# A fused four-layer stack on one core: three-part sums, exclusive backward scans and a quantiser factor without a power in the first feed-forward stage

### Which function is being tuned?

```python
def bi_wkv(r, k, v, w, u, time_emb):          # k is v here
    tf = sigmoid(sum(time_emb, -1))[:, None, None]
    decay = exp(-exp(w)) * (0.5 + 0.5 * tf)
    ek = exp(minimum(k, 30)); ekv = ek * v
    # forward and backward: a = a * decay + ekv_t ; b = b * decay + ek_t
    euk = exp(minimum(u + k, 30))
    num = nf + nb - ekv + euk * v
    den = df + db - ek + euk
    return sigmoid(r) * (num / maximum(den, 1e-8)) * (0.8 + 0.2 * tf)

def L0_ffn(x, w_gate, w_up, w_down):          # bitlinear = three-level weights, int8 activations
    def activation_quant(x):                  # x after rmsnorm(x) = x * rsqrt(mean(x*x) + 1e-6)
        scale = 127.0 / clip(max(abs(x), -1), 1e-5)
        return clip(round(x * scale), -128, 127) / scale
    gate = silu(bitlinear(x, w_gate)); up = bitlinear(x, w_up)
    return bitlinear(gate * up, w_down)
```

### Which lines change?

- The backward scan is exclusive: it adds first and then multiplies, from the element one further on (ek and ekv have a zero column behind them). The part "minus ek" falls away, so TensorE adds three parts; late_ratio loses its subtraction.
- The factor of the time embedding sits in a scaled unit matrix (identt) for the numerators, where it had been four passes over sigmoid(x) and a factor in rt1_of.
- The floor of 1e-8 is no longer a pass of VectorE (but for n = 3): ScalarE reads the denominator from PSUM, takes ln, a Relu with an offset, and exp; the Newton step reads PSUM with the floor in it.
- The factor that quantises is 127/max of the values before the norm, and needs no power; the factors that undo it (fx) still do and are formed later.
- The orders of work on VectorE, ScalarE and TensorE are changed to suit, and eight matmuls that keep TensorE busy come ahead of the first sums.

```diff
+LN_FLOOR = 18.420680743952367
 
...
+                act.wait_ge(s["den_ps"], n + 1)
+                for h in range(2):
+                    ins = sc.activation(r0[n][:, h * 512:(h + 1) * 512], ps[4 * (n % 2) + h][:], ACT.Ln, bias=magic[:, 2:3])
+                link(ins)
+                link(sc.activation(r0[n], r0[n], ACT.Relu, bias=magic[:, 3:4]))
+                sc.activation(r0[n], r0[n], ACT.Exp, bias=magic[:, 3:4], scale=-1.0).then_inc(s["r0_ready"], 1)
...
+            def invert_last():
+                act.wait_ge(s["n3_taken"], 2)
+                link(sc.activation(r0[3], dc[1], ACT.Ln))
+                sc.activation(r0[3], r0[3], ACT.Exp, scale=-1.0).then_inc(s["r0_ready"], 1)
...
+            act.wait_ge(s["tf2_ready"], 2)
+            for b in range(B):
+                ins = sc.activation(identt[:, b], identf[:], ACT.Copy, scale=tf[:, 0, b:b + 1])
+            ins.then_inc(s["identt_ready"], 1)
...
             ins.then_inc(s["wabs"], 1)
+            invert(0)
             act.wait_ge(s["ld_x"], 16)
-            link(sc.activation(y0t, x[:], ACT.Sigmoid))
-            act.wait_ge(s["tf2_ready"], 2)
-            for b in range(B):
-                yb = y0t[:, 2 * b:2 * b + 2]
-                sc.activation(yb, yb, ACT.Copy, scale=tf[:, 0, b:b + 1]).then_inc(s["sx_ready"], 1)
+            sc.activation(y0t, x[:], ACT.Sigmoid).then_inc(s["sx_ready"], 1)
             sc.preload_act_table_set("natural_log_exp_and_others")
-            invert(0)
+            invert(1)
+            euk(2)
             act.wait_ge(s["wscale_ready"], 1)
             ternary(0)
             decay_of(2)
-            invert(1)
-            euk(2)
             ternary(1)
-            euk(3)
 
             act.wait_ge(s["y0_ready"], KC)
             for i in range(T):
                 sc.activation(squares0[i], y0t[:, i], ACT.Square, accum_out=ss[:, i:i + 1]).then_inc(s["stat_sq"], 1)
-            ternary(2)
             act.wait_ge(s["scale_ready"], 1)
             for i in range(T):
                 sc.activation(y0t[:, i], y0t[:, i], ACT.Identity, bias=magic[:, 0:1],
                               scale=kq[:, i:i + 1]).then_inc(s["q_magic"], 1)
+            euk(3)
             invert(2)
             sc.preload_act_table(ACT.Silu)
+            act.wait_ge(s["fx_ready"], 1)
 
             def silu(i):
                 for h in range(2):
@@ -555,6 +567,8 @@
                 if p >= 1:
                     offset(a - 2)
                 silu(b)
+                if p == 0:
+                    ternary(2)
                 if p >= 1:
                     offset(b - 2)
                 square(a)
@@ -567,7 +581,7 @@
                     evict(b - 2)
                 if p == 1:
                     decay_of(3)
-            invert(3)
+            invert_last()
             for i in (T - 2, T - 1):
                 offset(i)
...
                 if back is not False:
-                    ve.tensor_tensor_scan(bwd[:, ::-1], decay0[n][:, NT:0:-1], src[:, ::-1], 0.0,
-                                          ALU.mult, ALU.add).then_inc(s["swept"], 1)
+                    ahead = (ek_pad if of_den else ekv_pad)[:, k, NT:0:-1]
+                    ve.tensor_tensor_scan(bwd[:, ::-1], ahead, decay0[n][:, NT:0:-1], 0.0,
+                                          ALU.add, ALU.mult).then_inc(s["swept"], 1)
...
-            def floor_ps(n):
-                dve.wait_ge(s["den_ps"], n + 1)
-                for h in range(2):
-                    ins = ve.tensor_scalar(dc[n % 2][:, h * 512:(h + 1) * 512], ps[4 * (n % 2) + h][:], 1e-8, None, ALU.max)
-                ins.then_inc(s["dc_ready"], 1)
-                dve.wait_ge(s["dc_ready"], n + 1)
-
             def newton(n):
                 dve.wait_ge(s["r0_ready"], n + 1)
                 d = dc[n % 2]
-                link(ve.tensor_tensor(d, d, r0[n], ALU.mult))
+                for h in range(2):
+                    c = slice(h * 512, (h + 1) * 512)
+                    ins = ve.scalar_tensor_tensor(d[:, c], ps[4 * (n % 2) + h][:], 1e-8, r0[n][:, c], ALU.max, ALU.mult)
+                ins.then_inc(s["dc_ready"], 1)
+
+            def newton_end(n):
+                dve.wait_ge(s["dc_ready"], n + 1)
+                d = dc[n % 2]
                 link(ve.scalar_tensor_tensor(d, d, 2.0, r0[n], ALU.subtract, ALU.mult))
+
+            def newton_last():
+                dve.wait_ge(s["r0_ready"], 4)
+                link(ve.tensor_tensor(dc[1], dc[1], r0[3], ALU.mult))
+                link(ve.scalar_tensor_tensor(dc[1], dc[1], 2.0, r0[3], ALU.subtract, ALU.mult))
...
-            def rt1_of(n, b, src):
+            def rt1_of(n, h, bank):
                 c = slice((n % KC) * P, (n % KC + 1) * P)
-                return ve.scalar_tensor_tensor(rt1[:, 2 * b:2 * b + 2, c], dc[n % 2][:, b * 256:(b + 1) * 256].rearrange("p (t c) -> p t c", t=2),
-                                               tf[:, 0, b:b + 1], src.rearrange("p (t c) -> p t c", t=2), ALU.mult, ALU.mult)
+                return ve.tensor_tensor(rt1[:, 4 * h:4 * h + 4, c], dc[n % 2][:, h * 512:(h + 1) * 512].rearrange("p (t c) -> p t c", t=4),
+                                        bank[:].rearrange("p (t c) -> p t c", t=4), ALU.mult)
...
+                link(ve.tensor_tensor_scan(nb[:, ::-1], ekv_pad[:, k, NT:0:-1], decay[:, NT:0:-1], 0.0, ALU.add, ALU.mult))
                 dve.wait_ge(s["euk_ready"], n + 1)
-                link(ve.tensor_tensor(gk, gk, ek[:, k], ALU.subtract))
...
             make_ekv(1)
+            make_gv(1)
             dve.wait_ge(s["wabs_sum"], 1)
             link(ve.tensor_scalar(wmean, ps[7][:, 0:3], 1.0 / (C * H0), 1e-5, ALU.mult, ALU.max))
             ve.reciprocal(wscale, wmean).then_inc(s["wscale_ready"], 1)
-            floor_ps(0)
-            make_gv(1)
+            clamp(2)
             sweep(1, False)
             newton(0)
+            newton_end(0)
             y0_of(0)
-            floor_ps(1)
-            clamp(2)
-            clamp(3)
-            sweep(2, True, back=False)
             newton(1)
+            newton_end(1)
             y0_of(1)
             dve.wait_ge(s["y0_ready"], KC)
             for h in range(2):
                 ve.tensor_reduce(amax[:, 4 * h:4 * h + 4], y0t[:, 4 * h:4 * h + 4], AX.X, ALU.max,
                                  apply_absolute_value=True).then_inc(s["stat_max"], 1)
+
+            def int_scale(c):
+                link(ve.tensor_scalar(kq[:, c], amax[:, c], 1e-8, 1.0 / 127.0, ALU.max, ALU.mult))
+                return ve.reciprocal(kq[:, c], kq[:, c])
+
+            def norm_max_of(c):
+                link(ve.tensor_tensor(ax[:, c], amax[:, c], r_[:, c], ALU.mult))
+                link(ve.tensor_scalar(ax[:, c], ax[:, c], 1e-5, None, ALU.max))
+
+            def down_scale(p):
+                c = slice(2 * p, 2 * p + 2)
+                dve.wait_ge(s["rms2_pow"], p + 1)
+                norm_max_of(c)
+                link(ve.tensor_scalar(fx[:, 1, c], ax[:, c], 1.0 / 127.0, wmean[:, 2:3], ALU.mult, ALU.mult))
+
+            dve.wait_ge(s["stat_max"], 2)
+            int_scale(slice(0, T)).then_inc(s["scale_ready"], 1)
+            clamp(3)
+            sweep(2, True, back=False)
             dve.wait_ge(s["stat_sq"], T)
             ve.tensor_scalar(ss, ss, 1.0 / C, 1e-6, ALU.mult, ALU.add).then_inc(s["stat_tok"], 1)
             sweep(2, True, back=True)
-            dve.wait_ge(s["stat_max"], 2)
-            dve.wait_ge(s["pow_ready"], 1)
-
-            def int8_scale(c, m_in):
-
-                link(ve.tensor_tensor(ax[:, c], amax[:, c], r_[:, c], ALU.mult))
-                link(ve.tensor_scalar(ax[:, c], ax[:, c], 1e-5, None, ALU.max))
-                ve.tensor_scalar(fx[:, 1, c], ax[:, c], 1.0 / 127.0, wmean[:, m_in:m_in + 1], ALU.mult, ALU.mult)
-                link(ve.reciprocal(kq[:, c], ax[:, c]))
-                link(ve.tensor_scalar(kq[:, c], kq[:, c], 127.0, None, ALU.mult))
 
...
-            int8_scale(slice(0, T), 1)
-            ve.tensor_scalar(fx[:, 0], ax[:], 1.0 / 127.0, wmean[:, 0:1], ALU.mult, ALU.mult)
-            ve.tensor_tensor(kq[:], kq[:], r_[:], ALU.mult).then_inc(s["scale_ready"], 1)
-            floor_ps(2)
...
+                rt1_of(3, h, ps[3 if h == 0 else 6]).then_inc(s["n3_taken"], 1)
+
             q0T_of(0)
             q0T_of(1)
             q0T_of(2)
             q0T_of(3)
+            dve.wait_ge(s["pow_ready"], 1)
+            norm_max_of(slice(0, T))
+            ve.tensor_scalar(fx[:, 0], ax[:], 1.0 / 127.0, wmean[:, 0:1], ALU.mult, ALU.mult)
+            ve.tensor_scalar(fx[:, 1], ax[:], 1.0 / 127.0, wmean[:, 1:2], ALU.mult, ALU.mult).then_inc(s["fx_ready"], 1)
             make_gv(2)
+            sweep(2, False, back=False)
+            dve.wait_ge(s["fx_ready"], 1)
             dve.wait_ge(s["ld_x"], 16)
             for p in range(T // 2):
                 a, b = 2 * p, 2 * p + 1
                 c = slice(a, a + 2)
                 gate_z(a)
                 if p == 0:
```

(117 more changed lines are left out.)

2 lines of the change are left out of this document (1 added, 1 removed).

### Where does the old version spend its time?

The page is one execution under the profiler, slowest core; times in us unless marked ns, Lnnn a source line. Parts: engine busy times, 40 slices in busy tenths (PEclk is TensorE's granted clock), DMA queues, the critical chain, the costliest instruction groups (busy, mean ns, idle before and its releaser), DMA issues.

```text
span 421.6 us, 7295 instructions
## 1 busy us (share of the span) xinstructions
PE 376.2 (89%) x2609; PEld 322.3 (76%) x2609; DVE 344.4 (82%) x509; ACT 286.4 (68%) x506; POOL 95.1 (23%) x103
## 2 busy tenths in 40 slices
PE   2999577869887789999999999999999998999885
PEld 2998555649764469999999999999987687887543
DVE  4999878999875999999999980399703688799986
ACT  5996986886965278767576767666643345688873
POOL 4000121100030233353533322256641000000000
PEclk9999979999998989999999999999999999999999
DMA  7700000000058374731052168473001500000002
GB/s 278 249 0 2 1 2 0 0 2 2 0 150 296 80 240 158 233 111 40 30 174 99 37 237 301 180 241 141 26 14 61 166 0 2 0 2 0 2 26 76
DMA packets 22691, 38.55 MB, mean 91 GB/s; under 512 B 2088, under 2 KB 17080, under 8 KB 22528
## 3 DMA queue, kind: packets, MB, share of 16 engines
q1 hardware_dynamic: 17120, 24.98, 18.0%
q0 software_dynamic: 2528, 7.08, 5.1%
q10 hardware_dynamic: 3008, 6.03, 3.9%
HBM read 32.97 MB, written 5.11 MB: 90 GB/s over the span
## 4 chain that ended last, share of the span: by engine, by line
PE 58%; DVE 25%; ACT 8%; issue 5%; DMA 2%; POOL 1%; ACTq 0%; SPq 0%; DVEq 0%
PE bank L1775 20%; PE bank L1753 19%; PE bank L1573 3%; PE bank L1838 3%; PE bank L1828 2%; DVE scr L865 2%; DVE scr L867 2%; PE bank L1603 2%; DVE big L1265 1%; PE bank L1745 1%; DVE big L999 1%; PE bank L1634 1%; DVE small L1004 1%; PE bank L1639 1%; DMA v<-in_kT 1%
## 5 line engine op out<-in xcount | busy, mean ns | idle before, releaser
L1753 PE MATMUL bank<-big,yT 128*128 x368 | 83.3, 379 | 0.0
L620 ACT ACTIVATE yT<-bank,big 128x128 f32<-128x128 f32 x184 | 52.5, 369 | 42.6 <-PE bank L1775 42.4
L1753 PEld LDWEIGHTS bank<-big,yT 128*128 128x128 f32 x368 | 68.1, 190 | 8.7 <-issue 0.4
L377 POOL TENSOR_TENSOR small<-small 128x2 f32<-128x2 f32 (+1 forms) x9 | 11.5, 1276 | 167.0 <-DVE small L1300 71.1
L425 POOL DMA_INDIRECT choice_rows<-yo,rowo x23 | 33.3, 1449 | 62.7 <-ACT yo L629 48.3
L410 POOL DMA_INDIRECT xg<-token_rows,rowi x23 | 31.9, 1387 | 52.4 <-PE bank L1745 32.9
L1573 PE MATMUL bank<-identf,scr 128*128 128x128 f32 x240 | 30.7, 286 | 5.6 <-DVE scr L867 5.6
L1573 PEld LDWEIGHTS bank<-identf,scr 128*128 128x128 f32 x240 | 29.4, 201 | 6.2 <-DVE scr L867 6.1
L1775 PEld LDWEIGHTS bank<-ygT,big 128*128 128x128 f32 x256 | 29.8, 192 | 1.9 <-issue 1.6
L1775 PE MATMUL bank<-ygT,big 128*128 128x128 f32 x256 | 29.9, 275 | 1.4 <-ACT ygT L612 1.4
L1775 PEld LDWEIGHTS bank<-ygT,w3T 128*128 128x128 f32 x256 | 29.7, 192 | 1.2 <-issue 0.9
(11 more groups left out here) (370 smaller groups left out, 811.0 us busy)
## 6 DMA issues: line engine op xcount, KB each, us to landing
big<-in_moe_w SPq DMA_DIRECT2D x16, 1024.0 KB, 6.7
v<-in_kT SPq DMA_DIRECT2D x2, 512.0 KB, 4.5
big<-in_gateT SPq DMA_DIRECT2D x1, 1024.0 KB, 7.0
big<-in_upT SPq DMA_DIRECT2D x1, 1024.0 KB, 9.1
big<-in_downT SPq DMA_DIRECT2D x1, 1024.0 KB, 11.6
x<-in_x_bsc SPq DMA_DIRECT2D x1, 1024.0 KB, 13.8
token_rows<-y POOLq DMA_DIRECT2D x4, 256.0 KB, 7.7
ek<-in_w3a ACTq DMA_DIRECT2D x1, 1024.0 KB, 7.5
```

The source lines that it names most:

```text
L620: ins = sc.activation(hT[j % 2][:, c], ps[1 + 2 * (j % 2) + c // 4][:, (c % 4) * P:(c % 4 + 1) * P], ACT.Gelu, bias=b1s[:, c, j:j + 1])
L1753: ins = te.matmul(ps[5 + 2 * (j % 2)][:, 0:C], hT[j % 2][:, c], big[:, bass.ds(at + (W2_AT + c * C), C)], start=(c == 0), stop=(c == IC - 1))
```

### How fast was the old version?

| | before |
|---|---|
| time, median of 3 | 424.56 us |
| span of the profiled execution | 421.6 us |
| PE busy | 376.2 us (89%), 2609 matmuls |
| DVE busy | 344.4 us (82%) |
| ACT busy | 286.4 us (68%) |
| POOL busy | 95.1 us (23%) |
| DVE busy, 9 to 26 us | 16.82 of 17 us |
| DVE busy, 26 to 58 us | 27.97 of 32 us (ACT 26.33) |
| DVE busy, 58 to 86 us | 26.01 of 28 us (ACT 22.61) |
| DVE busy, 86 to 123 us | 32.61 of 37 us (ACT 29.15) |
| PE busy, 160 to 270 us | 110.00 of 110 us |
| chain of waits, whole span | PE 58%, DVE 25%, ACT 8% |

### Faster or slower?

Run time went down by 1.1%.

| | before | after |
|---|---|---|
| time, median | 424.51 us (422.96 to 424.63, 4 runs) | 420.25 us (418.19 to 421.23, 4 runs) |
| span of the profiled execution | 421.6 us | 418.8 us (its own time 420.55 us) |
| PE busy | 376.2 us, 2609 matmuls | 365.4 us, 2477 matmuls |
| DVE / ACT busy | 344.4 / 286.4 us | 335.6 / 288.2 us |
| DVE's first gate multiply | 64.51 us | 61.48 us |

The changed kernel is faster by 1.2%: the ratio is 0.9885, with a 95% interval of 0.9846 to 0.9924. Run again beside other kernels it took 420.93 us, ratio 0.9876 (0.9838 to 0.9913). The predicted 417.2 us is 3 us too low; 420.25 lies inside the range by 0.05 us, and the second measurement lies outside it.

What follows compares the result with a forecast made beforehand. VectorE was taken to bound the kernel up to about 50 us, with TensorE-bound expert tiles later. Terms: 6.5 - 1.3 + 1.6 + 3 - 2.5 = 7.3 us gained, giving 417.2 us, range 413.8 to 420.3.

Steps and rivals of the forecast that it cites:

- quantising starts: ScalarE's quantising passes, ahead of the loop: start near 46.6 us, almost 10 us earlier than 56.32.
- first gate multiply earlier by: VectorE's first gate multiply, after deferred scans, clamp, fx factors and longer inverse: near 58.0 us, 6.5 us earlier.
- pair 0 of the loop longer by: Third weight's two ternary passes of 2.0 us on ScalarE, ahead of the squares in pair 0: cost 1.3 us.
- pairs 1 and 2 shorter by: In the loop, each pair wins about 0.8 us from the power's wait and fewer small operations; 1.6 in the sum.
- last factor earlier again by: Last pair's scale no longer follows the power and comes some 3 us earlier again.
- of that hidden by the last inverse: At the last pair, ScalarE's last inverse becomes the limit and hides 2 to 3 us; 2.5 in the sum.
- TensorE as a limit: Ahead of the quantising: little of the gain is lost on TensorE, which adds three parts and not four.
- Behind the stage: Router chain and TensorE-bound expert tiles, behind the last pair's stage, move forward unchanged.
- the late ratios' subtractions: Subtractions saved in the late ratios lie beside TensorE's work and bring nothing.
- The way to the slower side: ScalarE ends last throughout the loop, four pairs cost 2 us more each, 6.5 us eaten: 426.0 us; slower 0.04.

### Why was the prediction right in its direction, and its gain too large?

The forecast was 417.2 us, a gain of 7.3; measured were 420.25 us and 4.3. That this lies inside the range, whose end was 420.3, is luck: measured again the kernel took 420.93 us. The main cause of the gain is that the factor which quantises the tokens no longer waits for squares, power and two scans. The quantising on ScalarE starts at 46.16 us where it started at 56.32. With the power put back into that factor alone, behind squares, power and scans as before, the changed kernel took 426.63 us against 420.93 beside it: 5.7 us, more than the whole measured gain. Taken alone into the kernel before, the factors without the power gave 3.1 us (422.44). The other parts pay too, but only in this order, and part of the sum is given back further on. Term by term, in the profiled executions:

| term | forecast | measured |
|---|---|---|
| quantising starts | 46.6 us | 46.16 us |
| first gate multiply earlier by | 6.5 us | 3.0 us |
| pair 0 of the loop longer by | 1.3 us | 2.7 us (9.4 to 12.1) |
| pairs 1 and 2 shorter by | 1.6 us | 1.8 us (23.7 to 21.9) |
| last factor earlier again by | 3 us | 3.0 us |
| of that hidden by the last inverse | 2.5 us | 4.4 us |

The measured terms add up to 0.7 us, which is what the last pair's offsets gained (0.8). The rest was won behind them, where the forecast had nothing; the bullet on what lies behind the stage says how.

- **Ahead of the first gate multiply.** This term failed. The forecast put the gate multiply near 58.0 us, counted only work deferred on VectorE and ScalarE, and had no wait for TensorE; it came at 61.48. Before, the third inverse stood behind the quantising on ScalarE until 60.27 us, with its denominator complete at 57.3. With the quantising done 10 us sooner, it waits 4.57 us for the denominator, until 55.70. From there to the gate multiply are 5.8 us, so 58.0 would have needed it near 52.2. TensorE had been idle for 10 us, its granted clock was 0.50, and one part of a sum (eight tiles) took 3.78 us, not 1.95. The kernel before had the same half clock there (3.78 us for such a part, behind 5.62 us of idle time); new is that the path runs through it. With 42 matmuls of zeros in that gap (and 14 in the next) the clock stayed full, the denominator was there at 53.18 and the gate multiply started at 58.95 us: 2.5 of the missing 3.5 us. The rest is left at full clock too, since the way from denominator to gate multiply stayed 5.8 us. The trace agrees with the Trainium skill, "TensorE: Matmul & The Clock Gate", Part 1, by which the default state of the clock is the throttled one and activity releases it: the granted clock was 0.50 over 46 to 52 us, behind the idle stretch, and 0.90 over 52 to 58.
- **TensorE as a limit.** "Little of this is lost on TensorE, which now adds three parts and not four" was right as a statement, yet the sum gave the missing part no value. With a fourth part of zeros the changed kernel took 429.2 us, 8.3 more, and the quantising started at 53.07 us. With four parts TensorE, and not VectorE, set when the factor was ready.
- **Pair 0.** The ternary passes cost what was forecast: with them ahead of the inverse the pair took 10.5 us and not 12.1, 1.6 us against 1.3. The lower clock in the same pair (0.67 and 0.76 over 58 to 70 us, where the kernel before had 1.00) wasn't in the sum: with the zero matmuls the pair took 10.4 us, and with both 8.2.
- **The later pairs** went as forecast, 0.9 us each, from the power's wait and the small operations. With the power put back into the pairs' factors the kernel took 423.51 us, 2.6 more.
- **The end of the loop.** The mechanism was right, the size too small. The last factor is formed 0.4 us behind the last maximum where it was 4.8, as it stands ahead of a scan (2.3 us) and waits for no power (0.9 us). It came 5.2 us earlier, its offsets 0.8: the forecast of 2 to 3 us hidden measured 4.4, as not only the inverse but a table load and two evictions stand ahead, and all of them behind a silu that waited 3.47 us for TensorE. In an execution without the clock's dip ahead of that silu (0.64 over 92 to 95 us), of the kernel that differs only in the late ratios, the factor came 6.9 us earlier than in the kernel before, the offsets 3.4, so 3.5 were hidden. Letting the offsets pass the inverse gained nothing (421.55 us), since the Newton step that needs the inverse then stood on the path.
- **Behind the stage.** The forecast that this moves forward unchanged fits the two profiles only by parts that it hadn't named. The 0.8 us at the offsets became 1.7 at the first multiply of the next layer's input (y1): the last down projection starts 4.9 us behind the offsets and not 5.9, now that one part of the last sum stands ahead of it on TensorE and not two; no run tested this alone. The 1.7 us became 2.6 at the first expert matmul, and that is luck: nine matmuls of zeros ahead of it took 3.34 us in the kernel before and eight took 1.89 in the one after, but in another execution of the changed kernel nine took 3.07, and with only the power taken out of the kernel before they took 2.12. That the late ratios' subtractions bring nothing is shown: with them put back, executions at the same mean clock took the same time (417.8 to 418.7 us against 417.4 and 418.2).
- **The way to the slower side** was ScalarE ending last in every pair. It did so in pair 0 and at the end only; pairs 1 and 2 had almost no idle time on VectorE.

The executions of the changed kernel lie 3 us apart, about as much as the error of the forecast: 417.4 and 418.2 us at a mean clock of 0.975, 420.6 to 421.2 at 0.953 to 0.959. Two profiles of the same code up to the late ratios place 1.7 us of it between the start of pair 3 and the next layer's input (20.4 us against 22.1), behind a dip of the clock to 0.64 over 92 to 95 us that one of them has, and 0.8 us ahead of the loop. What stays open: why an execution has the dip or not; and how much of the 2.8 us that the floor cost when it was put back on VectorE is its own, since those executions lie 4.5 us apart.

The lowest medians came from small edits of the changed kernel: with only the third ternary passes moved into ScalarE's idle time ahead of the third inverse it took 417.46 us, ratio 0.9819 (0.9789 to 0.9849); with the zero matmuls as well 417.07 us, same ratio (0.9779 to 0.9859). Both are clearly faster than the kernel before. Against the changed kernel (0.9838 to 0.9913) the intervals overlap, and its own best executions took 417.4 and 418.2 us.

### What carries over to other kernels?

When a wait is taken away from one engine, look at what it waits for next, and at what clock that is made: here the third inverse had stood behind the quantising, and now waited 4.57 us for matmuls that ran at half clock, as they had before. A value that is ready earlier is worth only what its reader can use, so follow it to the reader's queue: taken out alone, the power made the factor 5.5 us earlier and the pass that reads it 1.1 us, and in the last pair 5.2 us became 0.8. Move such passes into idle time that the profile shows ahead of the point where they delay something.

### What did the runs show of the hardware?

- The same kernel has executions 3 us apart that differ in the mean granted clock of TensorE: 417.4 and 418.2 us at 0.975, 420.6 to 421.2 at 0.953 to 0.959. Two kernels may have to be compared at the same clock before a difference of 0.5% is believed. The mean clock alone doesn't rank executions, though: with the power put back into the pairs' factors, those at 0.967 took 424.7 to 425.5 us and those at 0.954 to 0.959 took 423.2 to 424.4. It matters whether a dip falls on the path, as the one near 92 us did (1.7 us).
- The exclusive backward scan (add, then multiply) takes what the inclusive one took: 2.26 to 2.29 us for 128x1024 in both kernels.
- Matmuls of zeros kept the granted clock at 1.00 over 36 to 58 us, at 0.22 us each for 128x512. Without them it was 0.68, 0.50 and 0.90 in the three stretches.
